# A four-layer network on one core: the experts' tokens are chosen inside the causal attention's last steps, three attentions' first stacks are loaded in the projection stages before them, and the distance attention's minima come in another order

**Profiler page.** How to read it: one execution, slowest core, us unless ns; L and a number is a source line. 1 busy time by engine, 2 the same in 40 slices (tenths; PEclk the granted TensorE clock), 3 DMA queues, 4 the chain that set the end, 5 groups by cost and what they waited for, 6 DMA issues and landing times. The chain is left out here.

```text
span 4238.1 us, 59114 instructions
## 1 busy us (share of the span) xinstructions
PE 3426.9 (81%) x16938; PEld 1813.2 (43%) x16938; DVE 3209.4 (76%) x5118; ACT 2300.1 (54%) x2735; POOL 1795.8 (42%) x1111
## 2 busy tenths in 40 slices
PE   6847887888869978859799995699986977777775
PEld 3412322223237756635344442599974531222112
DVE  6749999999978877737687885477774758888884
ACT  5756666666633335514366663222213648989995
POOL 0129999999951100022000000000024328888886
PEclk9969999999989989868799998899988987888888
DMA  3343222233223347537423230211123452343331
GB/s 110 123 168 129 103 107 90 112 120 120 96 76 114 109 134 172 142 92 260 125 71 76 67 79 34 90 50 40 40 80 99 145 151 86 111 119 109 116 106 65
DMA packets 291827, 448.77 MB, mean 106 GB/s; under 512 B 40183, under 2 KB 237432, under 8 KB 273262
## 3 DMA queue, kind: packets, MB, share of 16 engines
q1 hardware_dynamic: 241286, 389.33, 28.6%
q10 hardware_dynamic: 50408, 57.97, 5.2%
HBM read 314.06 MB, written 132.94 MB: 105 GB/s over the span
## 5 line engine op out<-in xcount | busy, mean ns | idle before, releaser
L1024 PE MATMUL mamba_psum<-mamba_hc,mamba_ident 128*128 128x512 f32 x1024 | 557.8, 649 | 201.8 <-DVE mamba_hc L930 168.1
L868 POOL TENSOR_TENSOR mamba_drive<-mamba_u,mamba_b_all 128x512 f32<-128x512 f32 x512 | 636.1, 1270 | 17.4 <-issue 9.0
L3296 POOL TENSOR_TENSOR distance_dist<-distance_dist,distance_least_all 128x2048 f32<-128x2048 f32 x128 | 576.5, 4536 | 136.1 <-DMA distance_least_all<-distance_least_rows 123.1
L916 ACT ACTIVATE mamba_psum<-mamba_dt,mamba_a_neg 128x512 f32<-128x512 f32 x512 | 334.8, 683 | 313.4 <-DVE mamba_hc L930 312.5
L958 DVE TENSOR_TENSOR_SCAN mamba_psum<-mamba_psum,mamba_drive 128x512 f32<-128x512 f32 x344 | 408.3, 1218 | 42.0 <-POOL mamba_drive L868 39.9
L2335 DVE TENSOR_REDUCE causal_row_max<-causal_psum 128x1 f32<-128x512 f32 x512 | 332.7, 683 | 113.3 <-PE causal_psum L2391 103.3
L1024 PEld LDWEIGHTS mamba_psum<-mamba_hc,mamba_ident 128*128 128x128 f32 x1024 | 171.1, 194 | 546.1 <-DVE mamba_hc L930 305.6
L2294 ACT ACTIVATE causal_probs<-causal_psum 128x1024 f32<-128x1024 f32 x256 | 252.4, 1022 | 118.1 <-PE causal_psum L2414 115.9
L3406 DVE TENSOR_SCALAR distance_dist<-distance_psum 128x1024 f32<-128x1024 f32 x192 | 227.0, 1220 | 115.7 <-PE distance_psum L3462 109.7
L3388 DVE TENSOR_REDUCE distance_least<-distance_psum 128x2 f32<-128x1024 f32 x256 | 294.8, 1214 | 20.9 <-PE distance_psum L3447 20.7
L3447 PE MATMUL distance_psum<-distance_shared_k_stacks,distance_shared_q_stacks 102*128 102x512 bf16 x512 | 212.8, 513 | 116.5 <-DVE distance_least L3388 53.7
(11 more groups left out here) (454 smaller groups left out, 8243.6 us busy)
## 6 DMA issues: line engine op xcount, KB each, us to landing
mamba_b_all<-bc SPq DMA_DIRECT2D x32, 1024.0 KB, 4.5
mamba_c_all<-bc SPq DMA_DIRECT2D x32, 1024.0 KB, 8.3
distance_least_all<-distance_least_rows SPq DMA_DIRECT2D x32, 1024.0 KB, 4.6
expert_weights_w<-L_ffn_w SPq DMA_DIRECT2D x16, 1024.0 KB
z<-mamba_in_z SPq DMA_DIRECT2D x8, 1024.0 KB
xc<-mamba_in_xc SPq DMA_DIRECT2D x8, 1024.0 KB, 4.1
dt<-mamba_in_dt SPq DMA_DIRECT2D x8, 1024.0 KB, 4.3
mamba_dt<-dt SPq DMA_DIRECT2D x8, 1024.0 KB, 4.8
```

Of the source, the lines that this page charges most:

```text
L868: pool.tensor_tensor(drive[:, n % RING], u[:, m % 2], b_all[:, s], ALU.mult).then_inc(drive_ready, 1)
L916: act.activation(ps[:, DECAY_BANK + n % RING], dt[:, slot, m], ACT.Exp, scale=a_neg[:, m, s:s + 1]).then_inc(decay_ready, 1)
L1024: pe.matmul(ps[:, Y_BANK + m % 2], ident[:, :], hc[:, n % RING], start=(s == 0), stop=(s == DS - 1)).then_inc(y_summed, 1)
L3296: pool.tensor_tensor(dist[:, g % 2, kt], dist[:, g % 2, kt], least_all[:, g % 2], ALU.subtract).then_inc(shifted, 1)
```

**Starting point.**

| | before |
|---|---|
| time, median of 3 | 4237.27 us (4236.48 to 4242.51) |
| profiled execution: time, span | 4239.85 us, 4238.1 us |
| TensorE busy | 3426.9 us, 81% of the span |
| VectorE busy | 3209.4 us, 76% |
| ScalarE busy | 2300.1 us, 54% |
| GpSimd busy | 1795.8 us, 42% |

**Computes.**

```python
# layer 1, attention: softmax attention of 16 heads within chunks of 64 tokens (and over the chunks' means)
# layer 2, attention: causal softmax attention, 16 heads of 16
# layer 2, ffn: each of 8 experts chooses k = 2.0 * 512 / 8 = 128 tokens of each batch
scores = jnp.einsum('ntd,ed->nte', x, gate_w)
probs = jax.nn.softmax(scores, axis=-1)
g, m = jax.lax.top_k(probs.transpose(0, 2, 1), k)
xin = x[batch_idx, m]
h = jnp.einsum('nekd,edf->nekf', xin, w1)
h = jax.nn.gelu(h, approximate=False)
h = jnp.einsum('nekf,efd->nekd', h, w2)
out = jnp.zeros((n, t, d), dtype=x.dtype).at[batch_idx, m].add(g[..., None] * h)
# layer 3, attention: weights by distance, 16 heads of 16
q2 = jnp.sum(q * q, axis=-1)
k2 = jnp.sum(k * k, axis=-1)
d2 = jnp.maximum(q2[..., :, None] + k2[..., None, :] - 2.0 * qk, 1e-12)
attn = jax.nn.softmax(-jnp.sqrt(d2), axis=-1)
```

**Modification.**

- The 16 rounds on VectorE, with their buffers and the probabilities' load and the places' store (now issued by GpSimd), move from the start of the experts' stage into the last four steps of the causal attention, 5, 5, 4 and 2 rounds after what VectorE does there already. The experts' stage starts with its loads of xn and of the places.
- In the three projection stages SyncE loads the next attention's stacks and v of batch 0, for all four groups of heads, before it issues the stores of the last batch; the attention stages no longer load them (the diff shows it for the causal attention; the other two lose the same lines). Their v tile and load semaphores move to the tiles that both stages share.
- In the distance attention ScalarE clamps the first unit of scores before it treats the minima, the second unit after, and copies the turned minima out before the first square root of the distances (it was after it). TensorE turns the minima after the fourth unit of second scores (it was the third).

```diff
--- before.py
+++ after.py
@@ -260,7 +260,15 @@
     def __init__(self, c):
         self.qs, self.ks = (c.sb(n, [P, NG, GH, T], BF16) for n in ("q_stacks", "k_stacks"))
         self.wo = c.sb("wo", [P, NG, D])
+        self.v = c.sb("v", [P, NG, TT, GH * QUAD])
         self.made, self.copied = c.sem("constants_made"), c.sem("constants_copied")
+        self.qk_loaded, self.v_loaded = ([c.sem(f"{n}_loaded{g}") for g in range(NG)] for n in ("qk", "v"))
+
+    def load_first(self, eng, g, q_in, k_in, v_in):
+
+        load_stack(eng, self.qs[:, g], q_in, 0, g, False, self.qk_loaded[g])
+        load_stack(eng, self.ks[:, g], k_in, 0, g, True, self.qk_loaded[g])
+        eng.dma_start(self.v[:, g], token_tiles(v_in, 0)[:, :, g * GH * QUAD:(g + 1) * GH * QUAD]).then_inc(self.v_loaded[g], DMA)
     def copy_rows(self, sp, q_rows, k_rows, made):
@@ -1182,7 +1190,13 @@
                     sp.wait_ge(gate_ready, b + 2)
                     sp.dma_start(token_tiles(gate_out, b), gate[:, :, :]).then_inc(gate_stored, DMA)
-                batches(sp, body)
+                with sp.Fori(0, NB - 1) as b:
+                    body(b, True)
+                sp.wait_ge(split.stored, (NB - 1) * split.STORES * DMA)
+                sp.wait_ge(v_stored, (NB - 1) * DMA)
+                for g in range(NG):
+                    attention.load_first(sp, g, q_out, k_out, v_out)
+                body(NB - 1, False)
                 for stored in (xn_stored, v_stored, gate_stored):
                     sp.wait_ge(stored, (NB + 1) * DMA)
                 sp.wait_ge(split.stored, (NB + 1) * split.STORES * DMA)
...
@@ -2266,8 +2279,6 @@
                     sp.wait_ge(pv_done, b * NG * TT + (g + 1) * TT + 2 * TT)
                     load_v(sp, b + 1, g)
-                for g in range(NG):
-                    load_stack(sp, qs[:, g], q_in, 0, g, False, qk_loaded[g])
                 with sp.Fori(0, NB - 1) as b:
                     load_next_qk(b, 0)
                     for g in range(1, NG):
@@ -2277,9 +2288,6 @@
             @block.scalar
             def _(act):
-                for g in range(NG):
-                    load_stack(act, ks[:, g], k_in, 0, g, True, qk_loaded[g])
-                    load_v(act, 0, g)
                 act.sem_inc(max_copied, GH)
                 act.sem_inc(p_ready, 2)
                 act.sem_inc(proj_copied, 1)
@@ -2370,11 +2378,18 @@
                     some(range(6, UA))
                     if first is not None:
                         split_maxima(*first)
-
+                    else:
+                        routing.rounds(dve, last_rounds.pop(0))
+
+                last_rounds = [range(0, 5), range(5, 10), range(10, 14), range(14, ROUNDS)]
                 for g in range(2):
                     maxima(0, g, range(UA))
                     split_maxima(0, g)
                 run(dve, step)
+
+            @block.gpsimd
+            def _(pool):
+                routing.pool(pool)
             @block.tensor
             def _(pe):
@@ -2470,7 +2485,42 @@
 assert TOP2 == P
-def stage_experts(nc, w, x_in, xn_in, s_in, probs_in, x_out):
+class Routing:
+
+
+    def __init__(self, nc, c, probs_in):
+        self.probs_in = probs_in
+        self.work = c.sb("work", [NB * NE2, T])
+        self.best = c.sb("best", [NB * NE2, TOP2])
+        self.place = c.sb("place", [NB * NE2, TOP2], mybir.dt.uint32)
+        self.place_f = c.sb("place_f", [NB * NE2, TOP2])
+        self.place_dram = nc.dram_tensor("experts_place_rows", (NB, NE2 * TOP2), F32, kind="Internal").ap()
+        self.loaded, self.step, self.found, self.stored = (c.sem(n) for n in ("probs_loaded", "top_step", "found", "place_stored"))
+
+    def pool(self, pool):
+        pool.dma_start(self.work[:, :], self.probs_in).then_inc(self.loaded, DMA)
+        pool.wait_ge(self.found, 1)
+        pool.dma_start(self.place_dram.rearrange("b (e j) -> (b e) j", e=NE2), self.place_f[:, :]).then_inc(self.stored, DMA)
+        pool.wait_ge(self.stored, DMA)
+
+    def rounds(self, dve, which):
+        for k in which:
+            eight = slice(8 * k, 8 * k + 8)
+            if k == 0:
+                dve.wait_ge(self.loaded, DMA)
+            else:
+                dve.wait_ge(self.step, 3 * k)
+            dve.max(self.best[:, eight], self.work[:, :]).then_inc(self.step, 1)
+            dve.wait_ge(self.step, 3 * k + 1)
+            dve.max_index(self.place[:, eight], self.best[:, eight], self.work[:, :]).then_inc(self.step, 1)
+            dve.wait_ge(self.step, 3 * k + 2)
+            dve.match_replace(self.work[:, :], self.best[:, eight], self.work[:, :], -1.0).then_inc(self.step, 1)
+            if k == ROUNDS - 1:
+                dve.wait_ge(self.step, 3 * ROUNDS)
+                dve.tensor_copy(self.place_f[:, :], self.place[:, :]).then_inc(self.found, 1)
+
...
@@ -2527,16 +2572,17 @@
             @block.sync
             def _(sp):
-                sp.dma_start(work[:, :], probs_in).then_inc(probs_loaded, DMA)
+                def load(b, r):
+                    sp.dma_start(xn[:, r], token_tiles(xn_in, b)).then_inc(in_loaded[r], DMA)
+                    sp.dma_start(place_all[:, r], place_dram[b].partition_broadcast(P)).then_inc(in_loaded[r], DMA)
+
+                for r in range(2):
+                    load(r, r)
                 load_first(sp)
-                sp.wait_ge(found, 1)
-                sp.dma_start(place_dram.rearrange("b (e j) -> (b e) j", e=NE2), place_f[:, :]).then_inc(place_stored, DMA)
-                sp.wait_ge(place_stored, DMA)
-                with sp.Fori(0, NB // 2) as i:
+                with sp.Fori(1, NB // 2) as i:
                     for r in range(2):
                         sp.wait_ge(done, (i * 2 + r) * GROUPS + GROUPS)
-                        sp.dma_start(xn[:, r], token_tiles(xn_in, i * 2 + r)).then_inc(in_loaded[r], DMA)
-                        sp.dma_start(place_all[:, r], place_dram[i * 2 + r].partition_broadcast(P)).then_inc(in_loaded[r], DMA)
+                        load(i * 2 + r, r)
             @block.gpsimd
             def _(pool):
...
@@ -2946,6 +2979,15 @@
                 with sp.Fori(0, NB - 2) as b:
                     body(b, 2)
                 body(NB - 2, 1)
+                sp.wait_ge(attention.made, 2 * NG)
+                sp.wait_ge(split.stored, (NB - 1) * split.STORES * DMA)
+                sp.wait_ge(norm_stored, (NB - 1) * 2 * DMA)
+                sp.wait_ge(v_stored, (NB - 1) * DMA)
+                for g in range(NG):
+                    attention.load_first(sp, g, q_out, k_out, v_out)
+                    for stack, row, norms in ((attention.qs, KQK, q2_out), (attention.ks, KQK + NPART, k2_out)):
+                        sp.dma_start(stack[row:row + NPART, g], norms[0][:, g * GH * T:(g + 1) * GH * T].rearrange(
+                            "a (h t) -> a h t", h=GH)).then_inc(attention.qk_loaded[g], DMA)
                 body(NB - 1, 0)
                 for stored, per_batch in ((v_stored, 1), (gate_stored, 1), (norm_stored, 2)):
                     sp.wait_ge(stored, (NB + 1) * per_batch * DMA)
...
@@ -3251,9 +3293,6 @@
             @block.sync
             def _(sp):
-                for g in range(NG):
-                    load_side(sp, 0, g, False)
-                    load_v(sp, 0, g)
                 sp.dma_start(bo[:, :], w["bo"].partition_broadcast(P)).then_inc(bo_loaded, DMA)
                 def spread_least(b, g):
...
@@ -3337,17 +3374,21 @@
                     if mid is not None:
                         b, g = mid
                         n = b * NG + g
+
+                        def floor_scores(u):
+                            act.wait_ge(s_done, n * UNITS + u + 1)
+                            act.activation(dist[:, g % 2, 0, u * 2 * T:(u + 1) * 2 * T], ps[:, pair(u)].rearrange("p h t -> p (h t)"),
+                                           ACT.Relu, bias=minus_floor[:, 0:1]).then_inc(above_floor, 1)
+
+                        act.wait_ge(pv_done, n * TT + 1)
+                        floor_scores(0)
                         act.wait_ge(a_min, n * UNITS + UNITS + 1)
                         act.activation(least[:, g % 2], least[:, g % 2], ACT.Relu, bias=minus_floor[:, 0:1]).then_inc(least_clamped, 1)
                         act.wait_ge(least_clamped, n + 1)
                         act.activation(least[:, g % 2], least[:, g % 2], ACT.Sqrt, bias=floor[:, 0:1]).then_inc(least_ready, 1)
-                    if mid is not None:
-                        for u in range(ACT_UNITS):
-                            act.wait_ge(s_done, n * UNITS + u + 1)
-                            if u == 0:
-                                act.wait_ge(pv_done, n * TT + 1)
-                            act.activation(dist[:, g % 2, 0, u * 2 * T:(u + 1) * 2 * T], ps[:, pair(u)].rearrange("p h t -> p (h t)"),
-                                           ACT.Relu, bias=minus_floor[:, 0:1]).then_inc(above_floor, 1)
+                        floor_scores(1)
```

(45 more changed lines are left out.)

4 lines of the change are left out of this document (removed).

**Predicted.** The prediction took the kernel as a serial chain of stages and priced each place by itself: about -28 us for the choice, -10 for first stacks, -22 for the minima order, sum -60, giving 4177 us, range 4140 to 4212.

**Effect.** Run time went down by 1.1%.

The changed kernel takes 4189.35 us (median of 4, 4185.54 to 4194.23) against 4238.71 us (median of 4): ratio 0.9885, 95% interval 0.9871 to 0.9900, 49 us less. One execution of a later variant, the one with the first stacks of two attentions loaded in these stages again, took 12986.88 us against 4169.79 to 4182.44 for its other five, and its median leaves it out.

What follows compares the result with a forecast made beforehand.

Steps and rivals of the forecast that it cites:

- The choice of the tokens: Experts' start and causal attention's end: some 41.5 us leave, the causal end slips 13 us, net about -28 us.
- First stacks: Three attentions' starts: 7 us saved at each, 5 to 6 us given back in causal and distance projections, net about -10.
- Order of the minima: Distance loop: relu of first scores in ScalarE's wait frees TensorE's bank sooner; 0.7 us in each of 32 steps, -22 us.
- The slower case: Distance loop: ScalarE waits for turned minima, 2 us in 32 steps, 64 us, about 4250 us; slower had chance 0.03.

Runs made afterwards that it cites:

- five variants: The changed kernel with one part undone each: old distance order 0.9938, early copy only 0.9916, early clamp only 0.9925, two stages' first stacks 0.9848, experts' choice 0.9938.

**Why the forecast of 4177 us came near, and which terms missed.**

The main cause of the 49 us is two gains of like size, and each was shown by undoing it alone: with the choice of the tokens put back at the experts' start the kernel took 4215.38 us, with the old order of the minima 4212.62 us, against 4189.35 (either way the ratio to the kernel before rose from 0.9885 to 0.9938, some 22 us). The early loads of the stacks, forecast as a gain of 10 us, cost about 7: they saved 6.6 us ahead of the chunk attention and lost 7.7 and 6.3 ahead of the other two. That the forecast of 60 us lies near the 49 is in part luck: the loads missed by 17 us one way, the order of the minima by some 7 the other.

**The choice of the tokens: right.** The forecast was 41.5 us off the experts' start and 13 us given back because the rounds delay VectorE's turns of the last outputs, net -28. In the traces 40.8 us left (before the change the gather's first load was issued at 2658.11, 41.8 us after the probabilities' load at 2616.33) and the causal attention grew by 11.8, net -29; undone, the median rose by 26 us (22 by the ratios). The reading that carried it was the idle time before each turn (6.35 and 2.04 us) against 2.31 us a round: the rounds filled it, overran it, and the last turn came 11.4 us after the one before instead of 4.5. From the attention's first score matmul that last turn came 10.4 us later than before; another 1.3 us of the 11.8, which the forecast did not have, are TensorE's next 16 projection matmuls, which took 6.73 us instead of 5.41 at a granted clock of 0.55 instead of 0.68.

**First stacks: the term that missed.** The forecast was 7 us gained at each of three attentions and 5 to 6 us lost again at two, net -10. The chunk stage did as said (the gap ahead of its first matmul fell from 12.8 to 6.2 us: the last load is issued at 1524 us in the trace, and the projection's matmuls beside it go on until 1543). At the causal and the distance attention the gap grew, from 17.4 to 25.1 and from 16.7 to 23.0 us, and with these two undone the ratio fell from 0.9885 to 0.9848, 0.0037 or some 16 us of 4240. In the five traces with the loads moved in these two stages the gaps are 22 to 25 us and 22 to 23, in the two without 17 to 18 and 16 to 17. The delay was mis-sized: 13 us of loads were counted and 5 to 6 us of them as a delay of the stage's end. In the causal stage they held SyncE 15.2 us, the six stores right behind them took 7.04 us to issue instead of 3.82, and the probabilities' store was issued 15.7 us after TensorE's last projection matmul began (3.7 us before the change), 12 us later. The stage may not end before that store has landed, and from its issue to the attention's next action, 6.6 us before, it now took 9.5. So the end came 15 us later, for 7 us of loading saved. The Trainium skill, "DMA: Bandwidth & Descriptors", section "Queues, rings and completion order", says that SyncE and ScalarE each own one row of rings and that on each DMA engine descriptors are consumed in ring order; the trace shows the stores behind the loads in SyncE's queue, the first issued at 2036.19 right after the last load, but not what the rings did.

**Order of the minima: size near, mechanism half right.** The forecast was 0.7 us in each of 32 steps, -22 us, from the earlier clamp of the first scores, which gives TensorE its bank back; the 0.7 was an estimate that no row showed. Undone, the time rose by 23 us and the distance attention by 28.2. But the earlier clamp alone saved 3.1 us of that stage, the earlier copy of the turned minima alone 10.4. What was not seen: the output projection, which comes in every fourth step, shares the bank of the turned minima and waits for that copy. In the 24 steps without a projection the clamp brings 21.20 to 20.87 us and both parts 20.75, 0.45 a step and not 0.7. In the six projecting steps of the loop both parts bring 25.05 to 22.86 us, 13 of the 28.2 us. In the old order TensorE stands idle 0.89 us ahead of the projection, which waits for the copy, and VectorE 1.97 us behind it; with the clamp alone these are 1.42 and 2.50, with the copy alone or both TensorE doesn't wait there. That the sum lies near the 22 is then luck in part.

A part of this is TensorE's clock, which the forecast did not have. In the traces it is granted at 1.00 or 0.50, 2.4 or 1.2 GHz. In a projecting step with the clamp alone the granted clock was 0.93 on the mean, and eight projection matmuls that took 1.99 us at full clock took 3.10; with both parts it was 1.00 throughout. The Trainium skill, "TensorE: Matmul & The Clock Gate", Part 1, tells of a gate that passes a part of the clock's pulses by how busy the array was, with two rates, 1.2 and 2.4 GHz; the trace agrees on the two rates: the same matmuls took 1.99 us at 1.00 and 3.10 us with a part of them at 0.50. Of the six projecting steps two were at 0.93 in the old order, three with the copy alone, five with the clamp alone and none with both, and such a step was 1.4 us longer (25.96 against 24.58 in the old order, 24.87 against 23.46 with the copy alone). At full clock the step took 24.58 us in the old order, 23.46 with the copy alone and 22.86 with both. In these six steps the two parts together saved 13 us and singly, added up, nothing; by these counts an estimated 8 of the 13 go with the lower clock (two steps fewer at it with both parts, one more with the copy alone, three more with the clamp alone, 1.4 us each), and the rest is there at full clock. What makes a step fall is not shown: with the copy alone TensorE did not stand idle ahead of the projection, and three of six steps fell.

**The slower case did not come.** The forecast named one way to end slower: ScalarE would stand waiting for the turned minima by 2 us a step. In 554 us of the changed loop ScalarE is busy 94%, and in 31 of the 32 steps it has no idle time ahead of the copy, in one 0.70 us. The time given for this case, about 4250 us, doesn't follow from its own terms either: 64 us lost on the forecast of 4177 make 4241.

**What stays open.** The chunk attention was 5.7 us shorter in the changed profile; in five variants with the same chunk stage it took 248.6 to 255.5 us, against 255.6 before, so this is not put down to the change. The way from the gather to the first expert took 93.6 us in the changed kernel's profile and 86.6 to 87.7 in the five variants (87.9 before). In that one profile the granted clock over the stretch was 0.81 on the mean, against 0.89 in the four variants that have this stage unchanged, and two of VectorE's waits for the places in it were 8.56 us long instead of 5.6 to 5.8. So it isn't put down to the moved choice of the tokens, which those four have too.

**What to carry to other kernels.**

Before work is tucked into another engine's slack, hold it against the idle time ahead of each instruction that releases something, one by one: what overruns comes back on the chain, and the rest is won. A load put ahead of the last stores in one queue is free only where the stage ends with other work; where the stage ends with those stores, it pushes the end back: here 15.2 us of loads put the last store off by 12, for 7 us saved. When several small reorders act on one buffer, undo them singly and together, and compare steps at the same granted clock: here 10 and 3 us alone made 28 us.

**What was not expected of the hardware.**

Six stores of one batch's parts, issued on SyncE, took 3.82 us in the last batch of the causal projection before the change (0.64 us each), 4.9 to 5.7 us in most earlier batches, and 7.04 us (1.17 each) straight behind 28 loads; in the other four traces with the loads there they took 5.4 to 6.6. The rounds of max, max_index and match_replace took the same time beside TensorE, and in part ScalarE, at work as alone, on 64 rows of 512: 0.675 us a max on the mean beside them and 0.686 alone, 0.677 a max_index and 0.668 a match_replace in both.
